# First sequence's rows read in halves of four head pairs, with the other transfers held meanwhile

### What is the reference?

```python
q = jnp.einsum('bte,hde->bhtd', xs, wq)      # xs = x[:, :, :128]; k and v likewise
wei = jnp.einsum('bhtd,bhsd->bhts', q, k) * HEAD_SIZE ** -0.5
wei = jnp.where(causal, wei, -jnp.inf)
wei = softmax(wei, axis=-1)
out = jnp.einsum('bhts,bhsd->bhtd', wei, v)
```

### What does the change do?

Sequence 0's rows are read in two halves of four head pairs each, on semaphores of their own, and each half releases its own six slots. SyncE waits until all of them have landed before it issues the load of x for sequence 3 and the writes of sequence 1's pieces. ScalarE reads sequence 0's key rows in halves too. The counts for the later sequences' rows are adapted. The fillers ahead of the first scores grow from 14 to 22.

```diff
--- before.py
+++ after.py
@@ -73,6 +73,7 @@
 WB = 3
 MISC = 8
 LATE = NB - 3
+RELOADS = [b // 2 if b % 2 else max(b // 2 - 1, 0) for b in range(NB)]
 HELD = 3 * 3 * QT
 
 
@@ -190,6 +191,7 @@
         part_hi, part_r, part_mid, part_low = sem("part_hi"), sem("part_r"), sem("part_mid"), sem("part_low")
         spread, zeros, k_ones = sem("spread"), sem("zeros"), sem("k_ones")
         qk_rows = [[sem(f"{name}_rows{i}") for i in range(2)] for name in ("k_and_even_q", "odd_q")]
+        first_rows = [sem(f"first_rows{u}") for u in range(2)]
         a_ps, a_max = sem("a_ps"), sem("a_max")
         nm_tok, nmT_ps, nmT_sb = sem("nm_tok"), sem("nmT_ps"), sem("nmT_sb")
         nm_rows = [sem(f"nm_rows{par}") for par in range(2)]
@@ -249,6 +251,12 @@
             dst = qT[rows, b % KB, par, :, :] if a == 0 else kT[rows, b % KB, :, :]
             eng.dma_start(dst, pieces_d[b % 2, a, 0:SPREAD[a], par]).then_inc(qk_rows[1 if a == 0 and par == 1 else 0][b % 2], 16)
 
+        def half_rows(eng, a, par, u):
+
+            rows, half = slice(64 * par, 64 * par + SPREAD[a] * HD), slice(4 * u, 4 * u + 4)
+            dst = qT[rows, 0, par, half, :] if a == 0 else kT[rows, 0, half, :]
+            eng.dma_start(dst, pieces_d[0, a, 0:SPREAD[a], par, :, 4 * T * u:4 * T * (u + 1)]).then_inc(first_rows[u], 16)
+
         block = ctx.enter_context(nc.Block())
 
         @block.sync
@@ -262,7 +270,10 @@
 
             def write_pieces(b):
                 for par in range(2):
-                    at_least(sp, qk_rows[par][b % 2], (48, 16)[par] * (b // 2))
+                    at_least(sp, qk_rows[par][b % 2], (48, 16)[par] * RELOADS[b])
+                if b == 2:
+                    for u in range(2):
+                        sp.wait_ge(first_rows[u], 64)
                 for ready, runs in ((part_hi, (2, 1)), (part_mid, (0, 2)), (part_low, (1, 0))):
                     sp.wait_ge(ready, b + 1)
                     for a in range(2 if b > 0 else 1):
@@ -273,13 +284,19 @@
                 if b < KB:
                     sp.wait_ge(q_zero, 2)
                     sp.wait_ge(k_ones, 2)
-                    if b == 0:
-                        sp.wait_ge(zeros, 32)
                 else:
                     sp.wait_ge(b_ps, 12 * (b - KB + 1))
-                for a in (1, 0) if b > 0 else (0,):
-                    for par in range(2):
-                        rows_of(sp, b, a, par)
+                if b == 0:
+                    sp.wait_ge(zeros, 32)
+                    for u in range(2):
+                        for par in range(2):
+                            half_rows(sp, 0, par, u)
+                    for u in range(2):
+                        sp.wait_ge(first_rows[u], 64)
+                else:
+                    for a in (1, 0):
+                        for par in range(2):
+                            rows_of(sp, b, a, par)
 
             load_x(1)
             load_x(2)
@@ -471,11 +488,12 @@
                 act.wait_ge(part_low, 1)
                 spread_run(act, 0, 1, 0)
 
-            def first_rows():
+            def first_keys():
                 act.wait_ge(spread, 96)
                 act.wait_ge(k_ones, 2)
-                for par in range(2):
-                    rows_of(act, 0, 1, par)
+                for u in range(2):
+                    for par in range(2):
+                        half_rows(act, 1, par, u)
 
             def high(b):
                 act.wait_ge(qk_ps, b + 1)
@@ -540,7 +558,7 @@
                             act.wait_ge(part_hi, 1)
                             spread_run(act, 0, 1, 1)
                         if s == -1:
-                            first_rows()
+                            first_keys()
                     if k == VOUT_SLOT and has(V):
                         v_out(s + 1)
                     if k == XT_SLOT and has(XT):
@@ -749,8 +767,10 @@
                 n = 12 * b + k
                 u, c, par, pairs = chunk(k)
                 bank = abank[n % 2]
-                if k < 2:
-                    pe.wait_ge(qk_rows[k][b % 2], (48, 16)[k] * (b // 2 + 1))
+                if b == 0 and c == 0:
+                    pe.wait_ge(first_rows[u], 64)
+                if b > 0 and k < 2:
+                    pe.wait_ge(qk_rows[k][b % 2], (48, 16)[k] * (b // 2 + b % 2))
                 at_least(pe, a_max, n - 1)
                 w = P if c < 2 else T
                 t = 0 if c < 2 else 1
@@ -885,7 +905,7 @@
                     return uses(s)[n]
                 for k in range(12):
                     if s == 0 and k == 0:
-                        keep_warm(14)
+                        keep_warm(22)
                     if 0 <= s < NB:
                         scores_a(s, k)
                     if k == NMT_SLOT and has(NMT):
```

### Where does the old version spend its time?

The page is one execution under the profiler, slowest core; times in us unless marked ns, Lnnn a source line. Parts: engine busy times, 40 slices in busy tenths (PEclk is TensorE's granted clock), DMA queues, the critical chain, the costliest instruction groups (busy, mean ns, idle before and its releaser), DMA issues. The chain is left out here.

```text
span 430.6 us, 7830 instructions
## 1 busy us (share of the span) xinstructions
PE 367.3 (85%) x2697; PEld 287.3 (67%) x2697; DVE 295.0 (69%) x837; ACT 199.6 (46%) x434; POOL 199.8 (46%) x305
## 2 busy tenths in 40 slices
PE   5468899999898687663898979999999999999991
PEld 2245567676575454432687758888898889888881
DVE  4249887988866535888997866684668784467443
ACT  2103656666655673763356334445343362333331
POOL 9720242642432442775233244464546573356551
PEclk9959999999999999998699889999999999799997
DMA  4635563463563000000000031120123123021301
GB/s 118 173 119 150 170 198 112 126 191 92 170 175 102 4 2 1 0 3 0 1 2 1 3 121 38 38 73 17 36 80 88 31 69 104 2 75 49 123 1 49
DMA packets 30262, 31.26 MB, mean 73 GB/s; under 512 B 3568, under 2 KB 23408, under 8 KB 30224
## 3 DMA queue, kind: packets, MB, share of 16 engines
q1 hardware_dynamic: 28380, 29.74, 23.2%
q10 hardware_dynamic: 1844, 1.04, 0.9%
HBM read 21.99 MB, written 8.59 MB: 71 GB/s over the span
## 5 line engine op out<-in xcount | busy, mean ns | idle before, releaser
L616 DVE TENSOR_REDUCE mx<-abank 128x2 f32<-128x512 f32 (+1 forms) x96 | 64.3, 685 | 30.2 <-PE abank L760 29.5
L394 POOL TENSOR_SCALAR_AFFINE_SELECT probs<-probs 128x1024 f32<-128x1024 f32 x32 | 34.9, 1092 | 72.5 <-ACT probs L492 72.5
L492 ACT ACTIVATE probs<-bbank 128x512 f32<-128x512 f32 x96 | 55.2, 604 | 25.7 <-PE bbank L774 24.7
L1267 POOL TENSOR_TENSOR act_lo<-act_in,act_hi 128x256 fp32r<-128x256 f32 x72 | 52.9, 756 | 27.0 <-ACT act_hi L1378 26.2
L1703 PE MATMUL mm<-hT_hi,w_hi 128*128 128x512 f32 x144 | 59.5, 413 | 2.1 <-DVE uw L1626 1.9
L1703 PE MATMUL mm<-hT_hi,w_lo 128*128 128x512 f32 x144 | 58.0, 403 | 0.0
L1703 PE MATMUL mm<-hT_lo,w_hi 128*128 128x512 f32 x144 | 58.0, 403 | 0.0
L1273 POOL TENSOR_TENSOR act_in<-half,uw 128x256 f32<-128x256 f32 x32 | 31.1, 973 | 55.6 <-DVE uw L1626 55.6
L1610 DVE SCALAR_TENSOR_TENSOR half<-half,mm 128x512 f32<-128x512 f32 x36 | 24.7, 685 | 38.2 <-ACT half L1383 38.1
L1378 ACT CAST act_hi<-act_in 128x256 fp32r<-128x256 f32 x72 | 27.7, 405 | 43.8 <-DVE act_in L1629 38.1
L1703 PE MATMUL dn<-w_hi,act_hi 128*128 128x256 f32 x144 | 41.1, 286 | 2.2 <-POOL act_lo L1267 2.2
(11 more groups left out here) (247 smaller groups left out, 813.7 us busy)
## 6 DMA issues: line engine op xcount, KB each, us to landing
wb<-shares SPq DMA_DIRECT2D x32, 256.0 KB, 3.3
qT<-pieces SPq DMA_DIRECT2D x16, 224.0 KB
pieces<-piece SPq DMA_DIRECT2D x15, 192.0 KB, 5.2
kT<-pieces SPq DMA_DIRECT2D x14, 192.0 KB
x<-in_L_attn_x SPq DMA_DIRECT2D x8, 256.0 KB, 5.6
out<-x SPq DMA_DIRECT2D x8, 256.0 KB, 3.0
pieces<-piece SPq DMA_DIRECT2D x15, 128.0 KB, 4.1
w<-in_L_ffn_w_down SPq DMA_DIRECT2D x1, 1024.0 KB, 6.5
```

Source lines behind the costliest of these rows:

```text
L394: pool.affine_select(out=part, in_=part, compare_op=ALU.is_ge, fill=0.0, base=0, pattern=[[0, 8], [1, P]], channel_multiplier=-1).then_inc ...
L492: act.activation(probs[:, u, k % 6, :], bbank[n % 3][:, :], ACT.Exp, scale=SCALE).then_inc(b_exp, 1)
L616: dve.tensor_reduce(mx[:, t, par, pairs[0]:pairs[-1] + 1], abank[n % 2][:, :].rearrange("p (h s) -> p h s", h=len(pairs)), AX.X, ALU.max). ...
L1267: pool.tensor_tensor(act_lo[:, j % 2, at].bitcast(F32R), act_in[:, j % 2, at], act_hi[:, j % 2, at], ALU.subtract).then_inc(lo_ok, 1)
```

### How long did it take before?

| | before |
|---|---|
| median of 3 runs | 431.96 us (430.55 to 434.98) |
| profiled execution | 432.58 us, its span 430.6 us |
| TensorE matmul busy | 367.3 us (85% of the span) |
| VectorE busy | 295.0 us (69%) |
| row maxima of the scores (L616) | 96 of 685 ns each |
| TensorE's wait for sequence 0's rows (L757) | 7.21 us |
| VectorE's splitting of one sequence (L636, L641, L645) | 0.69, 0.43 and 0.69 us |

### What happened to the run time?

The kernel now needs 1.1% more time.

The changed kernel is slower: 435.42 us median of 20 runs (431.61 to 439.16) against 430.74 us (427.38 to 435.21) for the kernel before. The ratio is 1.0112, with a 95% interval of 1.0089 to 1.0134, which is 4.8 us (0.0112 x 430.74). Medians and ranges are of all runs; the ratio leaves out the slow ones, 438.26 and 439.16 us of the changed kernel among them.

What follows compares the result with a forecast made beforehand. VectorE's maxima and splitting were to bound sequence 0, and sequence 1, waiting for its rows, was to start as before. About 0 for the start plus 1 us gave 432.8 us, range 428 to 436.5.

Steps and rivals of the forecast that it cites:

- about 0 for the start: Net term for sequence 1's start: at 35 to 37 us, as before, so sequence 0's earlier start gains about 0.
- about 21.5 us: Moment when all of sequence 0's rows would be in, for which sequence 1's writes now wait.
- some 2 us: Time for sequence 1's six writes to land after their issue, before its rows are read from about 27.5 to 28.5 us.
- slack: Sequence 1's rows, before the change, were in by 36.20 us at the latest, its scores reached without a wait.
- The second term sized too small: TensorE idles some 5 us ahead of sequence 1; slow scores after it would cost 1 to 2 us.
- The first scores of sequence 0: On TensorE, expected at about 19.5 us, 4.7 us earlier, with other transfers held and half the rows needed.
- The 2 us that a kept clock was to save in sequence 0: 22 fillers from 13.8 to 18.8 us keep TensorE's clock high ahead of sequence 0's scores, saving some 2 us more.
- where the forecast had 15.7: VectorE's end of sequence 0, near 30 us, after twelve maxima of 0.69 us and 1.8 us of splitting.
- The other side: Sequence 1's rows land by about 32 us since nothing crowds its writes, and 4 us are kept: 428 us.

### Why was the prediction wrong?

The main cause of the measured slowdown is the hold: SyncE keeps the six writes of sequence 1's pieces back until all of sequence 0's rows have landed. With these two waits taken out and everything else of the change left in, the kernel took 430.67 us and its ratio to the kernel before was 1.000 (0.9966 to 1.0034), against 435.42 us and 1.0112 with them. The hold put alone into the kernel before gave 1.006 (1.0028 to 1.0092). In the changed kernel the writes are issued 9.1 us after the first row read in place of 2.3, sequence 1's rows are read 3.1 us later, TensorE waits some 8 us in front of them, and its clock falls to 0.50.

- The forecast of 432.8 us against 431.96 us had no clear change, and 67% on a time within 1%. Measured were 1.12% more, a clear loss. The time itself, 435.42 us, lay inside the range of 428 to 436.5 us. The structure was right (the early start of sequence 0 is lost again at sequence 1), its cost was sized far too small.
- The step that failed is the term "about 0 for the start": sequence 1 was to start "as before". It started 23.6 us after the first row read, against 21.9 us, so this term was 1.7 us. Two things lay under it. The first is when its rows are read, forecast 0.75 to 1.75 us later and measured 3.1 us later: all of sequence 0's rows were in 8.6 us after the first issue (23.75 less 15.12) and not 7.2 ("about 21.5 us"), and the reads could be issued 3.4 us after the last write (30.62 less 27.26) and not "some 2 us", a figure that no row stood behind; in the kernel before, with the other transfers beside them, it was 5.45 us (26.75 less 21.30). Holding the other transfers was to speed sequence 0's rows, but it did so very little: read whole with nothing beside them they took 9.3 us to the first scores, against 9.9 us crowded. The second is slack: the rows were taken to be in before they were needed. With only the fillers lengthened in the kernel before, TensorE waited 0.23 and 0.43 us for them at this place, so there was next to none.
- Single executions scatter by up to 1.5 us in such a start, but the two groups stand apart: 23.5, 23.6 and 24.4 us in the three kernels with the hold, 20.1 to 21.9 us in the four without.
- The second term sized too small was the clock, put at 1 to 2 us. That the clock would fall in the idle time was right: 0.50 from 33 to 45 us. Filling the wait with 36 filler matmuls, which changes the clock and brings the rows no earlier, took the ratio from 1.0112 to 1.0057, so the clock costs about 2.4 us (0.7 to 4 us by the intervals). In the traces sequence 1 needed 16.5 us from its start to slot 1 of sequence 2, the second bank of the next sequence's scores, with the fallen clock, 13.95 us with the fillers and 13.4 us in the kernel before. The Trainium skill, "TensorE: Matmul & The Clock Gate", section "HAM oscillation — how this bites in real kernels", describes this pattern, a wait for a DMA after which the next stretch of matmuls starts at half rate; these traces agree, with 0.61 us for a matmul of 512 columns behind the wait and 0.39 us at full clock.
- The first scores of sequence 0 were put at 19.5 us, 5.2 us after the first read; measured were 6.3 us. The gain there was 3.5 us and not 4.7. The 2 us that a kept clock was to save in sequence 0 did come: its scores took 9.4 us (21.46 to 30.85) in place of 11.7 (24.19 to 35.93). TensorE was thus through with sequence 0's scores 15.7 us after the first read, 5.9 us earlier than before, and VectorE with their maxima after 16.5 us, where the forecast had 15.7. All of the 5.9 us went into the wait for sequence 1's rows.
- The other side was that rows of sequence 1 land by 32 us, since nothing crowds their writes, and 4 us are kept. It did not come: with the hold they were there 23.6 us after the first read, where 32 us is 17.7. Even without the hold, and with the clock kept at 1.00 by 16 fillers, the first scores of sequence 1 came 21.6 us after the first read, against 21.9 us before, and the ratio was 0.998 (0.9946 to 1.0015).
- The longer run of fillers neither cost nor gained anything by itself: 22 in place of 14 in the kernel before gave 1.0008 (0.997 to 1.0046).

So sequence 1's rows stood close behind the scores in the kernel before as well, although its trace shows no wait for them. An earlier start of sequence 0 by itself could win little, and no run here shows a gain from it.

### What carries over to other kernels?

A transfer that starts earlier is worth only what the next transfer in the chain allows: before the first stage's reads are sped up, look at when the second stage's data lands, and weigh what a delay of the second costs. A trace without a wait does not say how much slack there is. A hold on a DMA queue delays all that is behind it; put alone into the kernel before it won 0.5 us for the first sequence, issued the second's writes 7.5 us later, let its rows be read 2.6 us later and its scores start 1.6 us later. And where a wait moves on TensorE, count the slow clock behind it as well as the wait: here it was about half of the loss.

### What did the runs show of the hardware?

These row reads are slow without any competition. In the windows of the changed kernel, while only sequence 0's rows were under way (columns as above, the last two are the DMA share and GB/s):

```profile
17.00:19.00 2.00, 2.00 (x11) 0.92 (x10) 0.00 (x0) 0.20 (x1) 1.45 (x9) 1.00 0.38 136
19.00:21.00 2.00, 1.51 (x7) 0.48 (x5) 0.00 (x0) 0.45 (x2) 1.52 (x8) 1.00 0.40 145
```

and in the kernel before, with the x load and the six writes beside them:

```profile
17.00:19.00 2.00, 0.00 (x0) 0.00 (x0) 0.00 (x0) 0.20 (x1) 1.49 (x8) 1.00 0.58 166
19.00:21.00 2.00, 0.00 (x0) 0.00 (x0) 0.00 (x0) 0.00 (x0) 1.49 (x8) 0.74 1.07 318
```

Alone they moved 136 to 145 GB/s at a DMA share of 0.4; with the others beside them the same engines moved 318 GB/s, and the rows were hardly later. So the engines had room, and the hold left it empty.

A share of 0.38 to 0.40 of 16 engines is the work of 6.1 to 6.4 engines, at 22 to 23 GB/s each (136 / 6.1, 145 / 6.4); with the writes beside them it was 318 / 17.1, or 19 GB/s each. In the packet records of the kernel with the hold alone, 6 or 7 packets are under way at nearly any moment from 17 to 21 us. So the row reads seem to be slow because they keep only six or seven engines at work, and these are no slower than in the crowded stretch. The reads take their rows from `pieces` in 6 (keys) and 7 (queries) outer steps; that this number sets how many engines work, no run here tests.

The Trainium skill, "DMA: Bandwidth & Descriptors", section "Queues, rings and completion order", states that the descriptors of a ring are consumed in order. By this, writes issued behind the query rows on SyncE's queue should hardly hold these back. The run without the hold fits: the first half of the rows, issued ahead of the writes, was in time for scores at 6.7 us (6.4 us with the 16 fillers added) against 6.3 with it. The key rows go through ScalarE's queue, where this order says nothing of the writes; they were the rows that the weight load waited for last, by 0.43 and 0.99 us.

The same read of sequence 1's rows also took between 7.5 and 8.9 us from its issue to the first scores in two executions that differ only in fillers of TensorE, so a start read from one execution is good to about 1.5 us.
